# An earlier signal for the load of x, 16 chunks fewer in the attention, and the first graph's sums as three bf16 products

## What was changed

The zeroing of x's last tile, and with it the signal that SyncE waits for, moves ahead of the first sums, behind a wait for the sorted records. The count of chunks is worked out with 49 buckets in place of 50: 1088 become 1072 in the attention, and the second graph keeps its 832. The first graph's ring has four sets of eight chunks in place of two, and its parts are rounded to 32 chunks: 192, 512 and 256 in place of 192, 496 and 256. A record's f32 value is split in three bf16 parts: the upper half of its bits, the upper half of the first difference, and the upper half of the second. VectorE makes the two differences and a bf16 one-hot matrix, each for eight chunks in one instruction, and TensorE makes three bf16 products for each chunk where it made one f32 product, which the profile counts as two matmuls.

```diff
-        chunks = (edges + self.buckets * (P - 1)) // P
+        chunks = (edges + -(-keys // P) * (P - 1)) // P + (1 if self.tail else 0)
...
+    SETS = 4
...
-    part_chunks = [-(-((c * P + NB * (P - 1)) // P) // (2 * SC)) * 2 * SC for c in PARTS]
+    part_chunks = [-(-((c * P + NB * (P - 1)) // P) // (SETS * SC)) * SETS * SC for c in PARTS]
...
-        oring = rS.take(2 * SC, A0)
+        oring = rS.take(SETS * SC, A0)
+        rest1 = rS.ap[:, rS.at:rS.at + 2 * SC * EA].rearrange("p (c w) -> p c w", w=EA)
...
+        rest2 = rO.take(2 * SC, EA)
...
+        def upper(a, w):
+
+            return a.rearrange("p c w -> p (c w)").bitcast(BF16).rearrange("p (c w t) -> p c w t", w=w, t=2)[:, :, :, 1]
+        record16, rest1_16, rest2_16 = upper(oring, A0), upper(rest1, EA), upper(rest2, EA)
...
             v.wait_ge(s_sd, 16 * 4)
+            v.wait_ge(s_fill[2], 16)
+            v.memset(X[:, whole_tiles:TPAD, :], 0.0).then_inc(s_pre, 1)
             d.add(v.memset(acc0[:, TILES:TPAD, :], 0.0))
+            d.add(v.tensor_copy(iotab[:], iota[:]))
...
-                with v.Fori(0, (last - first) // (2 * SC)) as i:
-                    for s in range(2):
-                        v.wait_ge(s_bld[s], i * 16 + (16 * first // (2 * SC) + 16))
-                        v.wait_ge(s_mm[s], i * SC + (first // 2 + FREE))
-                        for c in range(SC):
-                            v.tensor_scalar(oh[:, s * SC + c, :], iota[:], oring[:, s * SC + c, EA:EA + 1], None, ALU.is_equal).then_inc(s_oh[s], 1)
-                for s in range(2):
-                    v.wait_ge(s_mm[s], last // 2 + FREE)
+                done = first // (SETS * SC)
+                with v.Fori(0, (last - first) // (SETS * SC)) as i:
+                    for s in range(SETS):
+                        v.wait_ge(s_bld[s], i * 16 + (16 * done + 16))
+                        v.wait_ge(s_mm[(s + 2) % SETS], i * SC + (done * SC + (SC if s >= 2 else 0) + FREE))
+                        v.sem_inc(s_vpass, 1)
+                        part, half = slice(s * SC, (s + 1) * SC), slice(s % 2 * SC, (s % 2 + 1) * SC)
+                        v.tensor_tensor(rest1[:, half, :], oring[:, part, 0:EA], record16[:, part, 0:EA], ALU.subtract).then_inc(s_oh[s], 1)
+                        v.tensor_tensor(ohb[:, half, :], iotab[:].unsqueeze(1).broadcast_to([P, SC, P]), record16[:, part, EA:EA + 1].broadcast_to([P, SC, P]), ALU.is_equal).then_inc(s_oh[s], 1)
+                        v.wait_ge(s_oh[s], i * 3 + (done * 3 + 2))
+                        v.sem_inc(s_vpass, 1)
+                        v.tensor_tensor(rest2[:, half, :], rest1[:, half, :], rest1_16[:, half, :], ALU.subtract).then_inc(s_oh[s], 1)
+                for s in range(SETS):
+                    v.wait_ge(s_mm[s], last // SETS + FREE)
...
             signal(s_sum0)
-            for s in range(2):
-                v.wait_ge(s_idx[s], 16 * ITERS[0])
-            v.wait_ge(s_fill[2], 16)
-            v.memset(X[:, whole_tiles:TPAD, :], 0.0).then_inc(s_pre, 1)
             make_onehots0(CH0[2], CH0[3])
...
+                        pe.wait_ge(s_bld[s], i * 16 + (16 * done + 16))
+                        pe.sem_inc(s_ppass, 1)
+                        pe.wait_ge(s_oh[s], i * 3 + (done * 3 + 3))
+                        pe.sem_inc(s_ppass, 1)
                         for c in range(SC):
-                            pe.wait_ge(s_oh[s], i * SC + (first // 2 + c + 1))
-                            pe.matmul(sumbank0[:, bass.ds(at[c], A0)], oh[:, s * SC + c, :], oring[:, s * SC + c, :], start=False, stop=False, skip_group_check=True).then_inc(s_mm[s], 1)
+                            n, u = s * SC + c, s % 2 * SC + c
+                            pe.matmul(sumbank0[:, bass.ds(at[c], A0)], ohb[:, u, :], record16[:, n, :], start=False, stop=False, skip_group_check=True)
+                            pe.matmul(sumbank0[:, bass.ds(at[c], EA)], ohb[:, u, :], rest1_16[:, u, :], start=False, stop=False, skip_group_check=True)
+                            pe.matmul(sumbank0[:, bass.ds(at[c], EA)], ohb[:, u, :], rest2_16[:, u, :], start=False, stop=False, skip_group_check=True).then_inc(s_mm[s], 1)
```

More of the change, by code:

```diff
@@ L127, in build @@
     KEPT = g2.cols - SORT
-    FILL = [2 * SC, 64, 64]
+    FILL = [2 * SC, 64, 16]
     FILLS = [g.chunks // f for g, f in zip(graphs, FILL)]
@@ L299, in build @@
         identb = sb("identb", [P, P], BF16)
+        iotab = sb("iotab", [P, P], BF16)
         ones = sb("ones", [P, P])
@@ L342, in build @@
         two = lambda a, at: [(a[:, 0:1024], at[:, 0:1024]), (a[:, 1024:CMAX], at[:, 1024:CMAX])]
-        assert CMAX - 1024 == 64
+        MORE = CMAX - 1024
+        assert 0 < MORE <= 64 and g2.chunks == CMAX
         assert TILES <= 7 * PB0 and TILES < 2 * PB
@@ L431, in build @@
         s_pre = sem("preset")
-        s_bld = pair("records0_back")
-        s_oh = pair("onehots0")
-        s_mm = pair("chunk_sums0")
+        s_bld = [sem(f"records0_back_{q}") for q in range(SETS)]
+        s_oh = [sem(f"onehots0_{q}") for q in range(SETS)]
+        s_mm = [sem(f"chunk_sums0_{q}") for q in range(SETS)]
         s_add = sem("sums0_in_sbuf")
@@ L877, in split_keys @@
                 if n == 2:
-                    d.add(v.tensor_scalar(k_, k_, float(DUMMY), None, ALU.min))
+                    d.add(v.tensor_scalar(k_, k_, float(DUMMY - 1), None, ALU.min))
                     own()
@@ L1068, in _ @@
                 d.add(v.tensor_copy(into[:, 0:1024], psum[:, first:first + 1024]))
-                d.add(v.tensor_copy(into[:, 1024:CMAX], bank[4][:, more:more + 64]))
+                d.add(v.tensor_copy(into[:, 1024:CMAX], bank[4][:, more:more + MORE]))
             own()
@@ L1606, in _ @@
                     a.wait_ge(s_sc[s], 16 * STARTS[q + 1] // 2)
[L1607 to L1610, removed]
+                with a.Fori(0, c // (SETS * SC)) as i:
+                    for s in range(SETS):
+                        a.wait_ge(s_mm[s], i * SC + (CH0[q] // SETS + FREE))
+                        a.dma_start(flat(oring[:, s * SC:(s + 1) * SC, :]), r0v[q][:, bass.ds((i * SETS + s) * (SC * A0), SC * A0)]).then_inc(s_bld[s], 16)
             a.wait_ge(s_par, 2)
@@ L1755, in _ @@
                             pe.matmul(bank[first + b], value[:, j, :], where16[:, j, b * 512:(b + 1) * 512], start=False, stop=False, skip_group_check=True)
-                        mm = pe.matmul(bank[4][:, more:more + 64], value[:, j, :], where16[:, j, 1024:CMAX], start=False, stop=False, skip_group_check=True)
+                        mm = pe.matmul(bank[4][:, more:more + MORE], value[:, j, :], where16[:, j, 1024:CMAX], start=False, stop=False, skip_group_check=True)
                     mm.then_inc(s_smm, 1)
@@ L1772, in sum_records0 @@
                     pe.matmul(bank[b], zero_l0, zero_r0, start=True, stop=False, skip_group_check=True)
[L1773 to L1776, removed]
+                done = first // (SETS * SC)
+                with pe.Fori(0, (last - first) // (SETS * SC)) as i:
+                    for s in range(SETS):
+                        _, at = nc.values_load_multi_w_load_instructions(off0[:, bass.ds(i * (SETS * SC) + (first + s * SC), SC)], engines=PE_ONLY, min_val=0, max_val=7 * 512 - A0, skip_runtime_bounds_check_because=CLAMPED)
+                        pe.wait_ge(s_bld[s], i * 16 + (16 * done + 16))
+                        pe.sem_inc(s_ppass, 1)
+                        pe.wait_ge(s_oh[s], i * 3 + (done * 3 + 3))
+                        pe.sem_inc(s_ppass, 1)
                         for c in range(SC):
-                            pe.wait_ge(s_oh[s], i * SC + (first // 2 + c + 1))
-                            pe.matmul(sumbank0[:, bass.ds(at[c], A0)], oh[:, s * SC + c, :], oring[:, s * SC + c, :], start=False, stop=False, skip_group_check=True).then_inc(s_mm[s], 1)
+                            n, u = s * SC + c, s % 2 * SC + c
+                            pe.matmul(sumbank0[:, bass.ds(at[c], A0)], ohb[:, u, :], record16[:, n, :], start=False, stop=False, skip_group_check=True)
+                            pe.matmul(sumbank0[:, bass.ds(at[c], EA)], ohb[:, u, :], rest1_16[:, u, :], start=False, stop=False, skip_group_check=True)
+                            pe.matmul(sumbank0[:, bass.ds(at[c], EA)], ohb[:, u, :], rest2_16[:, u, :], start=False, stop=False, skip_group_check=True).then_inc(s_mm[s], 1)
             pe.wait_ge(s_par, 2)
```

## What the kernel has to compute

```python
def reference(x, src, dst, edge_attr_64, edge_weight, ...):        # x: 6250 x 256
    edge_index = jnp.stack([src, dst])                             # 100000 edges
    x = x + _L0_gnn_ref(_layernorm(x), edge_index, edge_attr_64, ...)
    x = x + _L0_ffn_ref(_layernorm(x)[None], ...)[0]               # 8 experts, dense
    x = x + _L1_gnn_ref(_layernorm(x), ..., edge_weight, src, dst)
    x = x + _L1_ffn_ref(_layernorm(x)[None], ..., L1_ffn_edge_index)[0]   # 131072 edges
    return x

def _L0_gnn_ref(x, edge_index, edge_attr, u, batch, W1, b1, W2, b2):
    src = edge_index[0]
    sums = jax.ops.segment_sum(edge_attr, src, num_segments=n)     # 64 values of each edge
    counts = jax.ops.segment_sum(ones, src, num_segments=n)
    edge_attr_agg = sums / jnp.maximum(counts, 1.0)[:, None]
    combined = jnp.concatenate([x, edge_attr_agg, u[batch]], axis=1)
    return jax.nn.relu(combined @ W1 + b1) @ W2 + b2
```

## Baseline

| | |
|---|---|
| time, median of 3 runs | 5844.59 us (5844.53 to 5846.51) |
| profiled execution, its own time | 5860.2 us |
| its span | 5858.5 us |
| TensorE busy | 4169.2 us (71%) |
| VectorE busy | 2957.7 us (50%) |
| GpSimd busy | 4078.5 us (70%) |
| chain that ended last | GpSimd 39%, issue 23%, TensorE 16%, DMA 8%, VectorE 8% |
| mean granted TensorE clock | 0.843 |

### One profiled run, no edit

One profiled execution on the slowest core, in us unless ns is written; L12 is line 12 of the kernel. 1 busy time (PEld: TensorE's weight loads), 2 busy tenths in 40 slices (PEclk: granted clock), 3 DMA queues, 4 the chain that ended last, 5 costly groups with the idle time before them and its releaser, 6 DMA issues.

```text
span 5858.5 us, 83407 instructions
## 1 busy us (share of the span) xinstructions
PE 4169.2 (71%) x20395; PEld 2916.1 (50%) x20396; DVE 2957.7 (50%) x8995; ACT 1625.8 (28%) x2696; POOL 4078.5 (70%) x4233
## 2 busy tenths in 40 slices
PE   0000398998999999999925656555678888888870
PEld 0000145987555555555515555555455555555540
DVE  7789876444233333323225555555554444444447
ACT  4886573000222222222200000000233443433330
POOL 2777777507777777777777777777777777777770
PEclk9999997555999999999967777777768898988975
DMA  7222423432000000000003333334212111221226
GB/s 273 54 54 54 114 48 86 103 109 58 7 10 6 7 7 10 6 6 6 9 19 104 104 104 104 104 104 101 49 12 33 29 29 29 31 31 29 33 36 218
DMA packets 502596, 340.96 MB, mean 58 GB/s; under 512 B 375080, under 2 KB 422846, under 8 KB 500446
## 3 DMA queue, kind: packets, MB, share of 16 engines
q0 software_dynamic: 148352, 148.84, 12.6%
q1 hardware_dynamic: 305000, 112.31, 7.8%
q10 hardware_dynamic: 49142, 78.84, 4.4%
HBM read 231.48 MB, written 107.38 MB: 58 GB/s over the span
## 4 chain that ended last, share of the span: by engine, by line
POOL 39%; issue 23%; PE 16%; DMA 8%; DVE 8%; ACT 3%; ACTq 1%; DVEq 1%; SPq 0%; POOLq 0%
POOL rec L778 24%; POOL rD L813 9%; POOL rH L802 7%; PE psum L1755 4%; PE psum L1779 4%; PE psum L1891 4%; DMA rH<-xl,mring 3%; DMA rD<-gat,mring 3%; PE psum L1958 2%; DVE rX L960 1%; ACT rB L1541 1%; DMA mring<-rec 1%; DMA rS<-rec 1%; DVE rX L1517 1%; ACT rX L1556 1%
## 5 line engine op out<-in xcount | busy, mean ns | idle before, releaser
L778 POOL DMA_INDIRECT rec<-pring,iring x1518 | 1463.0, 964 | 665.3 <-issue 468.9
L813 POOL DMA_INDIRECT rD<-gat,mring x1088 | 1037.9, 954 | 354.2 <-issue 333.5
L778 POOL DMA_INDIRECT rec<-rD,iring x782 | 781.2, 999 | 339.6 <-issue 235.2
L1891 PE MATMUL psum<-rO,rH 128*128 128x128 f32 x3328 | 621.8, 373 | 555.0 <-DMA rH<-xl,mring 466.9
L802 POOL DMA_INDIRECT rH<-xl,mring x832 | 793.6, 954 | 279.2 <-issue 245.9
L1891 PEld LDWEIGHTS psum<-rO,rH 128*128 128x128 f32 x3328 | 602.3, 284 | 574.8 <-DMA rH<-xl,mring 221.3
L1273 DVE TENSOR_TENSOR rB<-rB,psum 128x256 f32 x832 | 350.6, 421 | 483.4 <-PE psum L1891 410.1
L1181 DVE SCALAR_TENSOR_TENSOR rX<-psum,gate,rX 128x256 f32 (+1 forms) x416 | 181.1, 479 | 779.3 <-PE psum L1822 774.5
L1619 ACT ACTIVATE rH<-psum,bnf 128x512 f32<-128x512 f32 x416 | 323.6, 778 | 873.9 <-PE psum L1808 873.9
L1958 PE MATMUL psum<-rB,rS 128*128 x832 | 484.5, 723 | 4.4 <-issue 4.4
L1779 PE MATMUL psum<-rS,rO 128*128 128x66 f32 x1888 | 413.0, 418 | 18.5 <-DVE rO L1122 17.2
(11 more groups left out here) (293 smaller groups left out, 5986.1 us busy)
## 6 DMA issues: line engine op xcount, KB each, us to landing
rec<-rB SPq DMA_DIRECT2D x59, 528.0 KB, 14.8
rS<-rec ACTq DMA_DIRECT2D x118, 264.0 KB
rB<-experts_out SPq DMA_DIRECT2D x13, 2048.0 KB, 10.8
rD<-in_edge_attr SPq DMA_DIRECT2D x45, 544.0 KB
rec<-pring,iring POOLq DMA_INDIRECT x1518
rD<-gat,mring POOLq DMA_INDIRECT x1088
rH<-xl,mring POOLq DMA_INDIRECT x832, 2.8
experts_out<-ham ACTq DMA_DIRECT2D x52, 256.0 KB, 2.1
```

The source lines that it names most:

```text
L778: pool.indirect_dma_start(into, bass.IndirectOffsetOnAxis(ap=iring[:, s, c:c + 1], axis=0), record, None).then_inc(s_sc[s], 16)
L813: pool.indirect_dma_start(r2[:, s, c * GW:(c + 1) * GW], None, gat_d[:], bass.IndirectOffsetOnAxis(ap=mring[:, s, c * R2:c * R2 + 1], axis ...
L1891: mm = pe.matmul(bank[4 * s + c // 2][:, at:at + P], rows1[:, s * SC + c, k * P:(k + 1) * P], oh[:, s * SC + c, :], start=True, stop=True)
```

## On the chip

The kernel now needs 3.5% less time.

The kernel after takes 5642.56 us (median of 4 runs, 5635.32 to 5647.15) against 5844.56 us before (4 runs, 5843.69 to 5846.51): a ratio of 0.9653 with a 95% interval of 0.9636 to 0.9670, 202 us less. The forecast was 5668 us, 5630 to 5725 us. The profiled execution took 5646.5 us with a span of 5644.7 us. Between the two profiled executions the spans differ by 213.8 us; the one of before (5860.2 us) lies 15.6 us above its timed median, the one of after 4 us above its own.

What follows compares the result with a forecast made beforehand. Scatters bound the second graph's gathers before, the dense layers after; gathers starting 155 us earlier plus 20 us from 16 fewer attention gathers sum to 175 us. Predicted 5668 us, range 5630 to 5725 us.

Steps and rivals of the forecast that it cites:

- this hand-over: Start of the second graph's gathers: set by GpSimd's 1358 scatters before, with the dense layers 84 us ahead; by the dense layers after.
- The first gather: Start of the second graph's gathers: near 2900 us instead of 3055 us, 155 us earlier.
- the sums: First graph's chunk sums: 366 us for 960 chunks, where 944 took 445 us, so 79 us earlier.
- The pace: VectorE in the first graph's sums: two differences and one comparison take 2.6 us for eight chunks, with waits about 2.8 us.
- The rest: First graph's sums: about 30 us on top for zeroing, the copy and the collision with x's load.
- TensorE was forecast to fit under VectorE: First graph's sums: 24 bf16 products take 1.11 us, twice that at the lower clock, and fit under VectorE's work.
- The restart of the scatters: GpSimd before the second graph: scatters resume at 1139 us instead of 1323 us and end near 2868 us instead of 3052 us.
- The dense layers: Between first graph's sums and second graph's gathers: they become the bound and end, store included, at about 2895 us.
- The attention: Attention's gathers: 16 fewer, at 954 ns plus 0.33 us between, give 20 us.
- The sum: Whole kernel: earlier start of the second graph's gathers plus fewer attention gathers, 175 us in all.
- the forecast's other case: If first graph's sums take 2.5 us or less for eight chunks, scatters bound again, about 30 us more gained: about 5638 us.
- The fear of a slower kernel: First graph's sums: operations not overlapped, over 4.7 us for eight chunks, dense layers end after 3080 us, about 5870 us; slower 0.02.

## Afterwards

### Why the prediction was right

**The main cause.** Behind the first graph's sums the second graph's gathers wait for two things: GpSimd's 1358 scatters, and the dense layers' last store. The change took away a delay of each: GpSimd no longer stands idle for 196 us between the first graph's scatters and the second's, so that the scatters end at 2852.3 us in place of 3050.2 us, and the first graph's sums are 123 us shorter, so that the last store is issued at 2858.7 us in place of 2971.0 us. The gathers start behind the later of the two, 192.6 us earlier. One edit alone moves them only until the other gate stands. The kernel with the early signal alone gained 57.8 us, since its gathers then waited for the dense layers (last store at 2974 us, first gather at 2978 us, 77 us earlier than before, GpSimd idle for 123 us). The kernel with the new sums and the 1072 chunks, but the signal where it was, gained 111 us, of which 23.2 us are the chunks' by a run of its own; its scatters ended at 2963 us, 117 us behind the last store, and its gathers started 87 us earlier than before. Part of those 87 us is the signal again, which came earlier because the sums in front of it were shorter. All together gained 202 us, 33 us more than 57.8 + 111. The forecast named this hand-over, the scatters as the bound before and the dense layers after, and the traces bear it out. In the kernel after the two are 6.3 us apart (scatters end at 2852.3 us, last store at 2858.7 us).

**Where the 213.8 us between the two profiled executions lie.** The second gather of the second graph starts 182.7 us earlier (2873.9 against 3056.6 us), its other gathers take 4.7 us less, the stretch between its last gather and the attention's first 0.5 us less, the attention's gathers 25.7 us less (1361.7 against 1387.4 us), and what follows them 0.3 us less.

**The first gather: forecast 155 us earlier, measured 192.6 us; this step was mis-sized.** The term that was off is the sums. The forecast gave them 366 us where they had taken 445 us, 79 us less. From the first product to the last they take 321 us (975.4 to 1296.7 us), 123 us less, and they start 3.6 us earlier. Two things made the forecast too long:
- The pace. The three vector operations were forecast at 2.6 us for eight chunks and take 1218 + 685 + 692 ns = 2.60 us. But 0.2 us of waits were added to them, and the groups start 2.58 us apart: a gap of 0.15 us stands before the second difference, and the rows of the other two operations overlap the end of the one before by as much together. 120 groups at 0.22 us make 26 us.
- The rest. 30 us were set down for zeroing, copying and the collision with the load of x. 321 us less 120 times 2.58 us leave 11 us. The load of x filled the DMA engines to 0.89 of their time between 1085 and 1130 us, and VectorE waited for records only 3.5 us in the whole of the sums.

TensorE was forecast to fit under VectorE with 24 products in twice 1.11 us at the lower clock, a price taken from a row of products of 20 columns where these have 64 and 66. It fits with more room, since at a granted clock of 0.5 (the level of 1.2 GHz) a product starts every 54 ns, 1.3 us for 24. An f32 chunk took two matmuls, one every 213 to 222 ns at the same clock (3.40 to 3.55 us for 16), four times the bf16 product's time at equal width. The Trainium skill, "TensorE: Matmul & The Clock Gate", section "Weight-path perf modes", says that weights of 128 columns load faster when they are not FP32. The traces agree with that: in the sums a load of 128x128 weights takes 132 ns in bf16 (kernel after) and 333 ns in f32 (kernel before), in the median. How much of the fourfold pace is the load is not shown.

**Why the sums became faster.** It took the ring and the products together: the ring alone gave 53 us, the products alone cost 15 us, and both gave 132 us. With the early signal in all four, the sums end at 1433 us with f32 products and two sets, 1448 us with bf16 products and two sets, 1380 us with f32 and four, 1301 us with bf16 and four. In a ring of two, a set is loaded only when its products are done, and its three vector operations need the whole set: VectorE waited 156 us for records and eight chunks took 3.83 us, more than the 3.55 us with f32 products. With four sets the loads are out of the way, and the pace is the slower of VectorE's 2.58 us and TensorE's work. With f32 products and four sets TensorE is busy without a pause from 1015 to 1260 us and sets 3.40 us; about 14 us of the 53 us that the four sets gave there are a stretch near the start at the higher clock level, by an estimate. The bf16 products bring TensorE under VectorE. The forecast reasoned about engines' work alone, and was right to leave the load out only because the ring has four sets.

**The restart of the scatters: forecast 1139 us, measured 1126.5 us.** The first set of the second graph's indices is staged while the last set of the first graph is still scattered, so that the restart has no gap. The last scatter ended at 2852.3 us, not 2868 us; 1.8 us of this are the reading of before, where the last scatter ended at 3050.2 us and not at 3052 us. In the forecast the dense layers came last, at 2895 us, so this term did not count there. In the kernel as measured it would have: with scatters until 2868 us, and the 5 us from the last scatter to the first gather that before has, the gathers would start at about 2873 us, 10 us later than they do.

**The dense layers: taken as unchanged, 14 us longer.** From the end of the sums to the last store they took 1544 us before and 1558 us after. In the trace of after four stretches of 116 us have a granted clock of 0.96, where each such stretch of before has 0.99; a kernel that differed only in that the zeroing behind the dense layers was cut into 13 pieces took 1551 us for them and had its last store at 2853.5 us, 5.2 us earlier. There the two gates meet: its last scatter ended at 2853.3 us, and its gathers waited for the scatters' side. What makes the clock dip was not found. In the four runs of the kernel after, time and mean granted clock go together: 5635.3 us at 0.859, 5638.6 at 0.857, 5646.5 at 0.855 and 5647.2 at 0.854.

**The held first gather: not forecast, 10 us at first and 5 us in the end.** The first gather starts 1.2 us into a zeroing of 128x13312 values on VectorE, and lasts 10.9 us where the others last 0.95 us. In the kernel before GpSimd was still scattering at that time. Half of it is made up for before the attention: from the second graph's first gather to the attention's first it takes 1281.0 us, and 1275.5 to 1276.8 us in the four kernels, before among them, whose first gather is not held. In the other three kernels with a held gather it takes 1281.3 to 1287.7 us; with the early signal alone nothing of the hold is made up for.

**The attention: forecast 20 us, measured 25.7 us** between the traces, and 23.2 us (with the interval of its ratio, 15 to 32 us) with the chunk count changed alone. 16 gathers at 1.276 us are 20.4 us; of the other 5 us about 4 are the mean time of a gather, 950 ns in place of 954 ns, over 1072 gathers, and the rest is idle time between them.

**The sum.** 155 + 20 = 175 us were forecast, which from 5844.6 us makes 5669.6 us; the 5668 us given are 2 us off that. The gathers' start gave more by 38 us, the held gather took 10 us back, the attention gave 6 us more and the other gathers of the second graph 5 us: 214 us between the traces, and 202 us between the medians of timed runs. The range, 5630 to 5725 us, held, but that the middle is only 25 us off is in part luck: the first graph's sums ended 48 us earlier than forecast, and the longer dense layers, 14 us, and the hold, neither of them forecast, took part of that back. The result, 5642.6 us, is nearer to the forecast's other case, 5638 us for sums at 2.5 us or less and the scatters as the bound; the gates stand 6.3 us apart. The fear of a slower kernel, that each set's operations are not overlapped, did not come true with four sets; at its worst, with two, eight chunks took 3.83 us, not 4.7 us.

### What to carry to other kernels

When a stage waits for two engines, write down when each would be ready before and after the change; the gain of an edit on one is cut off where the other stands, and here two edits gained 202 us together and 169 us when tried apart and added. Splitting the f32 products into bf16 ones paid here only because the ring behind them changed as well: with the old ring of two sets the same products made the sums 15 us longer. Before adding an allowance for waits or collisions, look whether the new ring has sets left to hide them.

### What the runs showed of the hardware

A GpSimd gather that starts while VectorE runs one long zeroing was held until it ended: 10.9 us against a zeroing of 11.15 us that had begun 1.2 us before. The gather ended 0.93 us after the zeroing, about one gather's usual time. So it was in the kernel after, in the kernel with the early signal alone, in that with a ring of two sets and in that with f32 products in a ring of four; with the zeroing in 13 instructions of 0.91 us the first gather took 0.98 us. The Trainium skill, "SBUF — State Buffer", section "SBUF: two separate sides", tells of a port pair that VectorE and GpSimd share, as an exclusive lock in which the loser blocks for the whole instruction; the VectorE operations that it names for it are those in a 2-port mode and those with two SBUF inputs. The held gather looks like such a block, but a zeroing has no SBUF input, and no run here shows its mode. Nor is it a block for everything on GpSimd: in the kernel before, while the same zeroing ran, from 2973.9 to 2985.1 us, GpSimd's scatters went on at 0.96 us each.

```profile
2974.61 0.96 POOL L778 DMA_INDIRECT rec<-pring,iring  x1 [0.30 <-issue]
2975.87 0.96 POOL L778 DMA_INDIRECT rec<-pring,iring  x1 [0.30 <-issue]
2977.14 0.96 POOL L778 DMA_INDIRECT rec<-pring,iring  x1 [0.30 <-issue]
```

Whether it is the kind of transfer, or that GpSimd had been waiting when the zeroing began, was not tried.
